# Mixture-of-experts and recurrence block: all gathers of the first expert in the front, and the last stage inside the main block

### Which function is being tuned?

```python
xn = layernorm(x)
# s: a selective state space layer over time, 16 states for each channel
xc = silu(causal_conv(xn, 4 taps) + conv_b)
proj = xc @ xproj_w.T                      # 128 columns for dt, 16 for B, 16 for C
delta = softplus(dt_in @ dtproj_w.T + dtproj_b)
h[t] = exp(delta[t] * A) * h[t-1] + delta[t] * B[t] * xc[t]
s = sum_n(h * C) + xn * D_param
# y: 8 experts, the best 2 for each row, 1024 places in each expert
disp[e, pos] = xn[row]                     # rows by expert
h = gelu(disp @ fc1_w + fc1_b)             # 512 -> 2048
eo = h @ fc2_w + fc2_b                     # 2048 -> 512
y = gate_0 * eo[idx_0, pos_0] + gate_1 * eo[idx_1, pos_1]
out = x + s * silu(y)
```

### What was edited?

- The front gathers all eight row tiles of the first expert, four into `got` and four into `s_acc`, which both now live through the kernel. The front loads x into these two buffers in turn. The identity is also kept from the front and no longer loaded in the main block.
- The first pass of the main block turns and splits all eight tiles before its first quarter. It has no gathers and no additions, and `part` is no longer zeroed.
- The block `tail` is gone. Its operations stand at the end of the main block, on the same parts of 256 rows. x and s are loaded during the last pass into buffers as they come free: `late`, which shares its space with the weights and activations, and others. The s rows of the last chunk stay in `s_acc` and are not stored and read again.
- ScalarE normalises all sixteen parts, then takes the Silu of all sixteen. The normalised rows have four places (`skip_rows`). VectorE does the product with D and the sum into s for all parts, then the product with y and the sum into x for all parts.

```diff
@@ front, SyncE, GpSimd
-        xin = sb("xin_sb", [P, 2, TPC, D])
+        xin = [keep["got"], keep["s_acc"]]
...
-                    for t in range(TPC):
-                        pool.indirect_dma_start(keep["got"][:, t, :], None, dr.xn,
+                    for t in range(TILES):
+                        pool.indirect_dma_start((keep["got"] if t < TPC else keep["s_acc"])[:, t % TPC, :], None, dr.xn,
                                                 bass.IndirectOffsetOnAxis(ap=keep["row"][:, 0, t:t + 1], axis=0)).then_inc(s_["first_rows"], 16)
...
-            pool.wait_ge(s_["first_rows"], 16 * TPC)
+            pool.wait_ge(s_["first_rows"], 16 * TILES)
@@ main_loop, buffers
+        with ExitStack() as room:
+            late = room.enter_context(nc.sbuf_tensor("late_rows", [P, 12, TPC, D], F32))
...
+        x_rows = [got[:], raw[:].rearrange("p (j d) -> p j d", d=D)] + [late[:, c] for c in range(6)]
+        s_rows = [delta[:], u[:]] + [late[:, c] for c in (6, 8, 7, 9, 10)] + [s_acc[:]]
+        y_rows = ([abuf[:, m] for m in range(NPQ)] + [part[:, 0:TPC, :], part[:, TPC:, :]] +
+                  [u[:], delta[:]])
+        skip_rows = [late[:, 11], ub[:].rearrange("p h k d -> p (h k) d")]
+        SLOTS = 2 * len(skip_rows)
@@ main_loop, SyncE
-            sp.dma_start(ident[:], a["ident"]).then_inc(s_["ident"], 16)
+            sp.dma_start(d_row[:], a["D"].to_broadcast([P, D])).then_inc(s_["d_row"], 16)
...
+                    if first and ends(e):
+
+                        sp.wait_ge(s_["x_turned"], TILES * NCH + 4)
+                        load_x(0)
...
+            sp.wait_ge(s_["exp"], 8 * LAST + 1)
+            load_s(0)
+            sp.wait_ge(s_["w_lo"], 2 * LAST + 1)
+            sp.wait_ge(s_["w_hi"], 2 * LAST + 1)
+            load_x(1)
+            sp.wait_ge(s_["l1"], 8 * LAST + 1)
+            for c in range(2, NCH):
+                load_x(c)
+            sp.wait_ge(s_["bmul"], 8 * LAST + 4)
+            load_s(1)
+            sp.wait_ge(s_["l2"], 8 * LAST - 3)
+            for c in (2, 3):
+                load_s(c)
+            sp.wait_ge(s_["l2"], 8 * LAST + 1)
+            for c in (4, 5, 6):
+                load_s(c)
+
+            sp.wait_ge(s_["h_turned"], GROUPS * NCH)
+            sp.wait_ge(s_["scan"], 8 * LAST + 2)
+            for g in range(2):
+                sp.wait_ge(s_[f"added{g}"], 64 * NCH)
+            for p in range(NP - 4):
+                load_y(p)
+            for p in range(2):
+                store(p)
+            for p in range(NP - 2, NP):
+                load_y(p)
+            for p in range(2, 4):
+                store(p)
+            for p in range(NP - 4, NP - 2):
+                load_y(p)
+            for p in range(4, NP):
+                store(p)
@@ main_loop, TensorE
-            for t in range(TPC):
-                turn_x(0, t, pm[:, t, :])
+            for t in range(TILES):
+                turn_x(0, t, pm[:, t, :] if t < TPC else pt[:, t - TPC, :])
...
-                        if first and begins(e) and s < 2:
-
-                            for t in (TPC + 2 * s, TPC + 2 * s + 1):
-                                turn_x(0, t, pt[:, t - TPC, :])
@@ main_loop, ScalarE
+            def normalise(p):
+                act.wait_ge(s_[f"x_chunk{p // 2}"], 16)
+                if p >= SLOTS:
+                    act.wait_ge(s_["whole"], p - SLOTS + 1)
+                for j in range(TPP):
+                    t = TPP * p + j
+                    op = act.activation(skip_part(p)[:, j, :], x_rows[p // 2][:, t % TPC, :], ACT.Identity, bias=shift[:, t:t + 1],
+                                        scale=keep["rstd"][:].rearrange("p c j -> p (c j)")[:, t:t + 1])
+                op.then_inc(s_["xn"], 1)
+
+            def silu(p):
+                act.wait_ge(s_[f"y_part{p}"], 16)
+                act.activation(half(y_rows, p), half(y_rows, p), ACT.Silu).then_inc(s_["silu"], 1)
+
+            act.wait_ge(s_["shift"], 1)
+            act.wait_ge(s_["l2"], 8 * LAST + 1)
+            act.wait_ge(s_["scan"], 8 * LAST + 2)
+            for p in range(NP):
+                normalise(p)
+            for p in range(NP):
+                silu(p)
@@ main_loop, GpSimd
                     if first and begins(e):
-                        gather(0, TPC)
                         low(0, 1)
-                        for t in range(TPC + 1, TILES):
-                            gather(0, t)
...
-                        if first:
+                        if first and not begins(e):
                             if i == 1:
-                                if begins(e):
-                                    pool.wait_ge(s_["cleared"], 3)
                                 stage_adds(e)
@@ main_loop, VectorE
-            for t in range(TPC):
-                low_x(0, t, pm[:, t, :])
-            dve.memset(part[:], 0.0).then_inc(s_["cleared"], 1)
-            dve.wait_ge(s_["cleared"], 3)
+            for t in range(TILES):
+                low_x(0, t, pm[:, t, :] if t < TPC else pt[:, t - TPC, :])
...
+            dve.wait_ge(s_["d_row"], 16)
+            dve.wait_ge(s_["summed"], GROUPS * NCH + 4)
+            scale(0)
+            for p in range(NP):
+                if p + 1 < NP:
+                    scale(p + 1)
+                add_skip(p)
+            gate(0)
+            for p in range(NP):
+                if p + 1 < NP:
+                    gate(p + 1)
+                add_x(p)
```

More of the change, by code:

```diff
@@ L56 @@
 NPQ = N // NQ
+TPP = 2
+NP = NT // TPP
 C_TAP, C_CONVB, C_DTB, C_ALOG = 0, TAPS, TAPS + 1, TAPS + 2
@@ L100, in front @@
         sb, psum, sems = memory(nc, ctx)
-        ident, tri, ones = sb("f_ident", [P, P]), sb("f_tri", [P, P]), sb("f_ones", [P, P])
+        ident, tri, ones = keep["ident"], sb("f_tri", [P, P]), sb("f_ones", [P, P])
         wg = sb("wg_sb", [P, KT, E])
@@ L172, in load @@
                 sp.wait_ge(s_["normed"], ch + 1)
-                sp.dma_start(xin[:, u], a["x"][ds(ch, 1)].rearrange("o p j d -> p (o j) d")).then_inc(s_[f"x_in{u}"], 16)
+                sp.dma_start(xin[u][:], a["x"][ds(ch, 1)].rearrange("o p j d -> p (o j) d")).then_inc(s_[f"x_in{u}"], 16)
             def store(ch, u):
@@ L491, in measure @@
                 for j in range(TPC):
-                    dve.bn_stats(stats[:, j, :], xin[:, u, j, :]).then_inc(s_["stats"], 1)
+                    dve.bn_stats(stats[:, j, :], xin[u][:, j, :]).then_inc(s_["stats"], 1)
                 dve.wait_ge(s_["stats"], (TPC + 2) * ch + TPC)
@@ L509, in norm @@
                 for j in range(TPC):
-                    op = dve.tensor_scalar(xn[:, u, j, :], xin[:, u, j, :], moments[:, u, j, 0:1], keep["rstd"][:].rearrange("p c j -> p (c j)")[:, ds(TPC * ch + j, 1)],
+                    op = dve.tensor_scalar(xn[:, u, j, :], xin[u][:, j, :], moments[:, u, j, 0:1], keep["rstd"][:].rearrange("p c j -> p (c j)")[:, ds(TPC * ch + j, 1)],
                                            ALU.subtract, ALU.mult)
@@ L650, in _, with main_loop @@
             dve.wait_ge(s_["indexed"], 1)
-def main_loop(nc, a, dr, keep):
+def main_loop(nc, a, dr, keep, out):
     with ExitStack() as ctx:
         sb, psum, sems = memory(nc, ctx)
-        ident = sb("m_ident", [P, P])
-        raw, got = keep["raw"], keep["got"]
+        with ExitStack() as room:
+            late = room.enter_context(nc.sbuf_tensor("late_rows", [P, 12, TPC, D], F32))
+        xTh, xTl = sb("xTh", [P, KT, CAP], F32R), sb("xTl", [P, KT, CAP], F32R)
         w1h, w1l = sb("w1h", [P, KT, QH], F32R), sb("w1l", [P, KT, QH], F32R)
+        hh, hl = sb("hh", [P, 2, HT, 512], F32R), sb("hl", [P, 2, HT, 512], F32R)
         w2h, w2l = sb("w2h", [P, HT, D], F32R), sb("w2l", [P, HT, D], F32R)
-        xTh, xTl = sb("xTh", [P, KT, CAP], F32R), sb("xTl", [P, KT, CAP], F32R)
-        hh, hl = sb("hh", [P, 2, HT, 512], F32R), sb("hl", [P, 2, HT, 512], F32R)
+        raw, got, s_acc, ident = keep["raw"], keep["got"], keep["s_acc"], keep["ident"]
         part = sb("part", [P, TILES, D])
@@ L667, in main_loop @@
         u, delta = sb("u_sb", [P, KT, CH]), sb("delta_sb", [P, KT, CH])
-        s_acc = sb("s_acc", [P, TPC, D])
         abuf = sb("a_sb", [P, NPQ, KT, CH])
@@ L673, in main_loop, with skip_part, half @@
         warm = sb("warm", [P, 2])
+        d_row, shift = sb("d_row", [P, D]), sb("shift", [P, NT])
         pm = psum("pm", [P, 4, 512])
         pt = psum("pt", [P, 4, 512])
-        s_ = sems("m_", """ident raw_in w_hi w_lo x_got0 x_got1 x_got2 x_got3 x_turned x_hi x_lo l1 gelu h_free l2
+        s_ = sems("m_", """raw_in w_hi w_lo x_got0 x_got1 x_got2 x_got3 x_turned x_hi x_lo l1 gelu h_free l2
             acc_free exp h_turned summed bmul scan b_in0 b_in1 d_in u_in0 u_in1 s_out0 s_out1 s_out2 s_out3
-            b2_in staged add_staged added0 added1 cleared biased carried act_at dve_at pool_at sp_at""")
+            b2_in staged add_staged added0 added1 cleared biased carried act_at dve_at pool_at sp_at
+            d_row shift xn skip whole silu gated sum out
```

(101 more changed lines are left out.)

### What did one profiled run look like?

The page is one execution under the profiler, slowest core; times in us unless marked ns, Lnnn a source line. Parts: engine busy times, 40 slices in busy tenths (PEclk is TensorE's granted clock), DMA queues, the critical chain, the costliest instruction groups (busy, mean ns, idle before and its releaser), DMA issues. The chain is left out here.

```text
span 2090.1 us, 30234 instructions
## 1 busy us (share of the span) xinstructions
PE 1879.0 (90%) x9032; PEld 1464.2 (70%) x9032; DVE 1836.4 (88%) x1959; ACT 1228.3 (59%) x1799; POOL 1335.5 (64%) x645
## 2 busy tenths in 40 slices
PE   6599938999999999999999999999999999999900
PEld 3233226888788888888888788888887888888800
DVE  6546649989998999899989998999899989998869
ACT  3267746556656665666556655666566656665443
POOL 1167776667866786678667866786678667866600
PEclk9799979999999999999999999999999999999955
DMA  8714363214521352135223511451245114511299
GB/s 285 283 42 97 109 213 64 84 65 133 106 85 65 131 108 83 65 126 117 74 73 122 121 62 70 135 122 61 67 140 122 61 61 146 121 61 60 56 306 381
DMA packets 88547, 244.78 MB, mean 117 GB/s; under 512 B 13168, under 2 KB 14192, under 8 KB 77168
## 3 DMA queue, kind: packets, MB, share of 16 engines
q1 hardware_dynamic: 70640, 207.30, 29.0%
q0 software_dynamic: 17536, 35.73, 9.5%
q10 hardware_dynamic: 256, 0.26, 0.1%
HBM read 171.56 MB, written 71.70 MB: 116 GB/s over the span
## 5 line engine op out<-in xcount | busy, mean ns | idle before, releaser
L1134 DVE TENSOR_TENSOR_SCAN a_sb<-a_sb,state,ub_sb 128x512 f32<-128x512 f32 x512 | 902.0, 1802 | 8.8 <-issue 6.6
L1041 POOL TENSOR_TENSOR ub_sb<-u_sb,brow_sb 128x1024 f32<-128x1024 f32 x256 | 630.1, 2461 | 388.5 <-DVE a_sb L1134 388.0
L786 PE MATMUL pm<-xTh,w1l 128*128 128x512 f32 x1024 | 424.8, 415 | 17.9 <-POOL w1l L1023 7.3
L786 PE MATMUL pm<-w2h,hl 128*128 128x512 f32 x1024 | 422.9, 413 | 0.2 <-DVE hl L1114 0.2
L788 PE MATMUL pm<-xTh,w1h 128*128 128x512 f32 x1024 | 403.0, 394 | 0.0
L788 PE MATMUL pm<-w2h,hh 128*128 128x512 f32 x1024 | 401.9, 393 | 0.0
L787 PE MATMUL pm<-xTl,w1h 128*128 128x512 f32 x1024 | 399.2, 390 | 0.0
L787 PE MATMUL pm<-w2l,hh 128*128 128x512 f32 x1024 | 398.6, 389 | 0.0
L1103 DVE SCALAR_TENSOR_TENSOR s_acc<-pt,ct_keep,s_acc 128x512 f32<-128x512 f32 x480 | 353.0, 736 | 19.8 <-PE pt L817 19.0
L935 ACT ACTIVATE a_sb<-delta_sb,neg_a_keep 128x512 f32<-128x512 f32 x512 | 330.3, 713 | 6.7
L817 PE MATMUL pt<-m_ident,a_sb 128*128 128x128 f32 x2048 | 306.2, 272 | 4.1 <-DVE a_sb L1134 4.1
(11 more groups left out here) (136 smaller groups left out, 2003.6 us busy)
## 6 DMA issues: line engine op xcount, KB each, us to landing
raw_keep<-in_w SPq DMA_DIRECT2D x64, 1024.0 KB, 4.8
brow_sb<-b_chunks SPq DMA_DIRECT2D x128, 256.0 KB, 3.3
moe_rows<-zeros_sb SPq DMA_DIRECT2D x5, 2048.0 KB, 16.9
xin_sb<-in_x SPq DMA_DIRECT2D x8, 1024.0 KB, 6.2
xn_rows<-xn_sb SPq DMA_DIRECT2D x8, 1024.0 KB, 8.6
delta_chunks<-ln_sb SPq DMA_DIRECT2D x8, 1024.0 KB, 5.9
u_chunks<-u_now_sb SPq DMA_DIRECT2D x16, 512.0 KB, 5.4
delta_sb<-delta_chunks SPq DMA_DIRECT2D x8, 1024.0 KB, 8.4
```

What stands on the lines that cost most here:

```text
L786: pe.matmul(out, sl, mh, start=start, stop=False)
L1041: pool.tensor_tensor(ub[:, h], u[:, 2 * h:2 * h + 2, :], brow[:, m % 2:m % 2 + 1, :].to_broadcast([P, 2, CH]), ALU.mult).then_inc(s_["bmul ...
L1134: op = dve.tensor_tensor_scan(abuf[:, m, 2 * h + k, :], abuf[:, m, 2 * h + k, :], ub[:, h, k, :], state[:, ds(col, 1)], ALU.mult, ALU.add)
```

### How fast was the old version?

| what | value |
|---|---|
| time, median of 3 | 2092.61 us |
| time of the profiled execution | 2091.88 us |
| its span | 2090.1 us |
| PE busy | 1879.0 us (90%) |
| DVE busy | 1836.4 us (88%) |
| ACT busy | 1228.3 us (59%) |
| POOL busy | 1335.5 us (64%) |
| 300 to 320 us | PE 11.57, DVE 6.38, ACT 11.08, POOL 11.90 of 20 us |
| 340 to 380 us | PE 38.74, DVE 40.00, ACT 24.24, POOL 28.80 of 40 us |
| 2020 to 2090.1 us | PE 0, DVE 65.40, ACT 31.45, POOL 0 of 70.1 us; DMA share 1.00, 385 GB/s |

### Faster or slower?

New time over old: 0.9842, so faster.

The kernel after takes 2057.91 us (median of 4 runs, 2056.01 to 2059.86), the kernel before 2092.86 us in the same comparison. The ratio is 0.9842, 95% interval 0.983 to 0.9854: 35 us faster by the medians. The profiled execution took 2058.19 us, its span is 2056.4 us.

The account below looks back on a forecast made before the run. TensorE and VectorE were taken as busy almost throughout the middle, which only shifts, and VectorE as bounding the last stage. 2092.6 + 4.6 - 12.6 - 17 - 1 = 2066.6; predicted 2067 us, range 2059 to 2075.

Parts of the forecast that it names:

- the gap between VectorE's last sum and the last stage: Between VectorE's last sum and its first last-stage operation: 17 us vanish with x and s loaded during the last expert.
- the last stage: End of the kernel, bound by VectorE with the same operations: stays near 77 us, removing small stalls gives 1 us.
- the end of the front: Four more GpSimd gathers ahead of the front's last product: product, store and end of front come 4.6 us later.
- the first expert: TensorE no longer waits for identity, gathers or low parts, exponentials end ten us earlier: 12.6 us less in the sum.
- The feared way to a slower kernel: Last stage: four row places make ScalarE and VectorE alternate, 24 us; first expert gives nothing; about 2104 us; slower 0.02.

### Why was the prediction right in direction and too small in size?

Main cause of the 35 us: the last stage moved into the main block, with x and s loaded for it during the last expert. By itself, with front and first expert as they were, it made the kernel 23.3 us faster (2067.06 against 2090.35 us). The rest is the first expert, 16.5 us shorter, less a front 4.9 us longer.

- Predicted for the gap between VectorE's last sum and the last stage: 17 us vanish. Measured: 17.0 us before, 0.1 us after. The gap was 4.9 us of last transfers, 3.8 us of a change of blocks with nothing moving, and 8.3 us for the first loads and the first normalisation. Both kinds of cost are real: with the first x and s loaded late but no change of blocks the gap was 20.2 us; with x and s loaded early but a change of blocks it was 9.3 us.
- Predicted for the last stage: 1 us, from "same operations before and after". This step failed. The kernel before had no stalls to remove there: VectorE's operations followed each other without a wait for a load through all sixteen parts. The stage went from 78.7 to 72.8 us, 5.9 us. The number of operations was the same, but not what each waits for. Before, three of a part's four operations used the result of the operation just ahead and followed at 1.26 us, the fourth at 1.15 us; after, another part's operation stands between them and all follow at 1.14 us: 48 x 0.12 = 5.8 us. With the plain order put back, in which one of two depends, the stage took 76.7 us. That shows 3.9 of the 5.9 us by experiment; the other 2 us are the 16 operations more that depended before, read from the rows. The Trainium skill (Perfetto Trace Analysis, "DVE / Act Engine Instruction") has the next instruction of an engine begin its reads before the profiler's end of the one ahead; the operations of 1.22 us that follow at 1.14 us agree. Whether the new order alone would have gained this in the separate last block was not tried: there the stage ran the DMA engines at a share of 1.03 and 394 GB/s, after, with loads made early, at 0.79.
- Predicted for the end of the front: 4.6 us later, from four more gathers ahead of a product. Measured: the main block starts 4.9 us later. On one chip, counted from the first gather to that start, it takes 17.25 us with four gathers and 22.2 us with eight, 5.0 us.
- Predicted for the first expert: 12.6 us, all from the eight row tiles and the identity being there at once, ten of it from ScalarE's exponentials ending earlier. Counted from the start of the main block, they end 11.6 us earlier (16.6 against 28.2 us), and the first pass is 16.5 us shorter. With the additions of zeros put back it was 4.9 us longer again, so tiles and identity are worth 11.6 us, close to the 12.6. The missing term is the eight additions of zeros to spare rows, which the kernel before made in its first pass and the kernel after leaves out, and for which the prediction had no price. GpSimd issues them, they move its product onto VectorE's scans, a pair of scans then took 7.17 us instead of 2.45 us, and TensorE stood idle for 5.15 us until they were done. The Trainium skill (SBUF — State Buffer, "Who interferes with whom") says that a VectorE instruction with two SBUF inputs contends with a GpSimd instruction that reads SBUF, and that the order of issue decides which of the two is blocked. The scans have two such inputs, and their rows agree: with the product of GpSimd ahead they stretch, with the scans ahead GpSimd's operation does; no run here shows which port it is.
- The feared way to a slower kernel, ScalarE and VectorE taking turns for want of places, did not come: with four places ScalarE waits 0.75 us in each part for VectorE, and VectorE never for ScalarE.

In sum: 17 + 12.6 - 4.6 + 1 was forecast, 17 + 16.5 - 4.9 + 5.9 came (the last sum came 0.7 us less early than the first pass gives). The time came out at the lower end of the range because two terms that the trace of before could have given were left out: the waits between dependent operations (1.24 us and 0.02 us against 1.15 us in the chain of waits) and the additions, whose trace is scans of up to 6.8 us in the first expert.

### What carries over to other kernels?

Count for each operation of a bound engine whether it needs the one just ahead; putting an independent one between was worth 0.12 us for each of 48 here, 5.8 us. Work that looks free on GpSimd is not when it shifts GpSimd's tensor operations onto VectorE's: compare the longest with the median duration of the same VectorE operation before calling it off the path. A separate last block costs the last transfers ahead of it, the meeting and its first loads, 17 us here; load for it while the engines still work.

### What did the runs show of the hardware that was not expected?

- The change of blocks took 3.8 us with idle DMA queues (1996.00 to 1999.80 us in the kernel before), and with transfers under way the new block started 7.4 us behind the last sum, 6.8 us behind SyncE's last issue, though the program waited for none of them.
- A scan of 128x512 takes 1.25 us at the least, 1.28 us in the median and 6.8 us at the most (kernel before, 300 to 360 us, in the first expert):

```profile
L1134 DVE TENSOR_TENSOR_SCAN a_sb<-a_sb,state,ub_sb x14: 1252/1277/6829, 302.9 to 355.9; 128x512 f32<-128x512 f32 x14
```

- TensorE's granted clock fell behind both a long and a short wait. In the kernel before it was 0.85 of full speed from 320 to 340 us (it has the levels 1.2 and 2.4 GHz, so part of the stretch ran at the lower one) after TensorE had stood idle for 6.50 us until 322.47; its products took 0.63 us there instead of 0.39 us, until about 325.6. In the kernel after, the wait was 1.88 us, until 312.88, and the products from 313.77 to 316.96 took 0.63 us too. So the shorter wait did not spare the lowered clock. The stretches of before, then the two of after:

```profile
300.00:320.00 20.00, 11.57 (x50) 9.07 (x48) 6.38 (x6) 11.08 (x19) 11.90 (x7) 0.89 0.48 126
320.00:340.00 20.00, 17.39 (x76) 13.97 (x76) 20.00 (x17) 16.04 (x23) 17.45 (x8) 0.85 0.52 106
```

```profile
300.00:320.00 20.00, 18.12 (x74) 14.47 (x74) 11.96 (x11) 18.61 (x28) 12.05 (x5) 0.91 0.35 138
320.00:340.00 20.00, 20.00 (x104) 16.57 (x103) 19.71 (x20) 17.99 (x26) 12.63 (x6) 1.00 0.23 79
```
